# Turning each expert tile's rows on VectorE instead of TensorE, and rounding the first expert's weights on GpSimd

### What does this kernel compute?

```python
xn = layernorm(x)
# attention: 16 heads of 16, 128 features each
q_p, k_p = elu(q @ proj) + 1, elu(k @ proj) + 1
attn = (q_p @ (k_p.T @ v)) / (q_p @ k_p.sum() + 1e-8)
# 8 experts, the top 2 of each token, hidden size 1024
logits = xn @ Wr + br
weights = softmax(where(logits >= second_largest, logits, -inf))
h = gelu(xn @ W1[e] + b1[e])
out_e = h @ W2[e] + b2[e]
return x + (attn @ W_out.T + b_out) + sum_e(weights[:, e] * out_e)
```

### What was edited?

The rows of tiles 1 and up are loaded by four DMAs, each of which places a 64-feature strip of all tokens on 32 partitions as 32x32 squares, and a fifth that brings weights and numbers. VectorE turns every square in one transpose instruction between the second and the third pair of hidden chunks. The squares interleave features differently, so the rows of W1 are laid out to match. Tile 0 is loaded in that order of features by seven DMAs and still turned on TensorE. ScalarE and VectorE split the turned rows from SBUF instead of PSUM; the third output group uses the bank so freed, and a wait of `ffn1` goes. Full tiles compute the second layer's first six chunks for two token groups before the last two. In the last batch GpSimd also makes the rounded part of expert 0's weights, and VectorE's small routing steps come earlier.

```diff
-    Y_BANK = [NUM, DEN, F[3]]
+    Y_BANK = [NUM, DEN, WK[0]]
+        def load_first_rows():
+            sp.wait_ge(grow_free, 1)
+            for s in range(SUB):
+                for k in range(KT):
+                    sp.dma_start(grow[:, s, k * P:(k + 1) * P].rearrange("p (i a) -> p i a", a=32),
+                                 xg[s * P:(s + 1) * P, 0:D].rearrange("p (i k a) -> k p i a", k=KT, a=32)[k]).then_inc(grow_ld, 16)
+            sp.dma_start(grow[:, :, W_COL:W_COL + E + 8],
+                         xg[0:T, W_COL:W_COL + E + 8].rearrange("(s p) c -> p s c", p=P)).then_inc(grow_ld, 16)
+
         def load_rows(g, first):
             sp.wait_ge(grow_free, g + 1)
-            sp.dma_start(grow[:, :, :],
-                         xg[bass.ds(first, T), :].rearrange("(s p) c -> p s c", p=P)).then_inc(grow_ld, 16)
+            tile = xg[bass.ds(first, T), :]
+            for i in range(4):
+                sp.dma_start(gblk[32 * i:32 * i + 32, :, :, :].rearrange("b j k a -> b j (k a)"),
+                             tile[:, 64 * i:64 * i + 64].rearrange("(j b) c -> b j c", b=32)).then_inc(grow_ld, 16)
+            sp.dma_start(gtok[:, :, :],
+                         tile[:, W_COL:W_COL + E + 8].rearrange("(s p) c -> p s c", p=P)).then_inc(grow_ld, 16)
...
# TensorE
         def ffn1(...):
-            if m == 3 and not first:
-                pe.wait_ge(y_rdy, SUB * g + SUB)
         def tile(g, e, w, n=SUB):
             for m in range(MT):
                 ffn1(g, w, m, n)
-            rows_T(g + 1)
+            for chunks in (range(MT - 2), range(MT - 2, MT)):
+                for s in range(2):
+                    ffn2(g, w, s, chunks, outputs=SUB - n + 1 if s == n - 1 else 1)
             if n == SUB:
-                for s in range(n):
-                    ffn2(g, w, s)
-            else:
-                for chunks in (range(MT - 2), range(MT - 2, MT)):
-                    for s in range(n):
-                        ffn2(g, w, s, chunks, outputs=1 if s < n - 1 else SUB - n + 1)
+                ffn2(g, w, SUB - 1)
...
-        rows_T(1)
...
# ScalarE
         def rows_hi(g):
-            act.wait_ge(gx_full, g + 1)
+            act.wait_ge(gx_turned, g)
             for k in range(KT):
-                A(gxh[:, k, :], WK[k][:, 0:T], ACT.Copy).then_inc(gxh_rdy, 1)
+                A(gxh[:, k, :].rearrange("p (j b) -> p j b", b=32), gx32[:, :, k, :], ACT.Copy).then_inc(gxh_rdy, 1)
# final_iteration: the four weights_hi(0, 0, c) go; first_rows_hi() at u == 28 (rows_hi(0) was at 26)
...
# VectorE
+        def turn_rows(g):
+            dve.wait_ge(grow_ld, FIRST_ROWS_INC + ROWS_INC * g)
+            V.transpose(gx32[:, :, :, :].rearrange("p j k b -> p (j k b)"),
+                        gblk[:, :, :, :].rearrange("p j k a -> p (j k a)")).then_inc(gx_turned, 1)
         def tile(g, e, t, w, next_weights=False):
-            for q in range(MT // 2):
-                hidden_lo(g, q)
+            hidden_lo(g, 0)
+            hidden_lo(g, 1)
+            turn_rows(g + 1)
+            hidden_lo(g, 2)
+            hidden_lo(g, 3)
             finish(g, e, t, w, next_weights)
...
# GpSimd, after the last batch's rows are sent
+        def split_weights(c):
+            if c == 0:
+                pool.wait_ge(w1_ld, 16)
+                pool.wait_ge(kv_done, NT * NB)
+            if c == PIECES // 2:
+                pool.wait_ge(raw_ld, 16)
+            cols = slice(c * PIECE, (c + 1) * PIECE)
+            nc.gpsimd.tensor_copy(wh[0][:, cols], wraw[:, cols]).then_inc(wh_rdy, 1)
             pool.wait_ge(wh_rdy, c + 1)
             last = nc.gpsimd.tensor_tensor(wl[0][:, cols], wraw[:, cols], wh[0][:, cols].bitcast(F32), ALU.subtract)
```

More of the change, by code:

```diff
@@ L186, in build @@
     grow = sb_at("grow", [P, SUB, ROWW], F32, r_xin)
+    gblk = sb_at("gblk", [P, T // 32, KT, 32], F32, r_xin)
+    gtok = sb_at("gtok", [P, SUB, E + 8], F32, r_xin + 3 * KB)
+    gx32 = sb_at("gx32", [P, T // 32, KT, 32], F32, r_xin + 8 * KB)
     h32 = sb_at("h32", [P, MT, T], F32, r_wt)
@@ L300, in build @@
     gx_full = sem("gx_full")
+    gx_turned = sem("gx_turned")
     gxh_rdy = sem("gxh_rdy")
@@ L318, in build @@
     TURN = 2
+    FIRST_ROWS_INC = 16 * 7
+    ROWS_INC = 16 * 5
     STACK_INC = 16 * 12
@@ L454, in _ @@
         sp.wait_ge(sent, SENT_INC * NB)
-        load_rows(0, 0)
+        load_first_rows()
         sp.dma_start(wraw[:, 2048:4096], experts[0][:, 2048:4096]).then_inc(raw_ld, 16)
@@ L609, in project, with first_rows_T @@
             last.then_inc(proj_full, 1)
-        def rows_T(g):
-            pe.wait_ge(grow_ld, 16 * g + 16)
-            pe.wait_ge(grow_free, g + 1)
+        def first_rows_T():
+            pe.wait_ge(grow_ld, FIRST_ROWS_INC)
             for k in range(KT):
@@ L782, in final_iteration @@
                 if u == 27:
-                    rows_T(0)
+                    first_rows_T()
                 if u == 28:
@@ L846, in _, with ffn1 @@
         final_iteration(NB - 1)
-        def ffn1(g, w, m, n=SUB, first=False):
+        def ffn1(g, w, m, n=SUB):
             w1 = [t[w][:, 0:2048].rearrange("p (k h) -> p k h", k=KT) for t in (wh, wl)]
@@ L895, in ffn1_last @@
                 pe.wait_ge(feat, 32 * NB - 3 + m)
-            ffn1(0, 0, m, first=True)
+            ffn1(0, 0, m)
         pe.sem_inc(y_full, SUB)
@@ L1032, in state, with first_rows_hi, rows_hi @@
               scale=1.0 / DOWN).then_inc(state_rdy, 1)
-        def rows_hi(g):
-            act.wait_ge(gx_full, g + 1)
+        def first_rows_hi():
+            act.wait_ge(gx_full, 1)
             for k in range(KT):
                 A(gxh[:, k, :], WK[k][:, 0:T], ACT.Copy).then_inc(gxh_rdy, 1)
+        def rows_hi(g):
+            act.wait_ge(gx_turned, g)
+            for k in range(KT):
+                A(gxh[:, k, :].rearrange("p (j b) -> p j b", b=32), gx32[:, :, k, :], ACT.Copy).then_inc(gxh_rdy, 1)
         def iteration(b, first=False):
@@ L1104, in final_iteration @@
                     state(b)
-                if u == 23:
-                    weights_hi(0, 0, 0)
                 if u == 24:
                     copy_att(b, 0, ATT_LAST)
[L1109 to L1114, removed]
                 if u == 28:
+                    first_rows_hi()
                     copy_att(b, 1, ATT_LAST)
-                if u == 30:
-                    weights_hi(0, 0, 3)
         def weights_hi(e, w, c):
[L1122 to L1128, removed]
+            if c == 0:
                 act.wait_ge(raw_ld, 32 * e + 16)
@@ L1430, in residual, with first_rows_lo, first_rows_tokens @@
                             xres[:, 2 * i:2 * i + 2, :], ALU.add).then_inc(o_rdy, 1)
+        def first_rows_lo():
+            for k in range(KT):
+                dve.wait_ge(gxh_rdy, k + 1)
+                last = V.tensor_tensor(gxl[:, k, :], WK[k][:, 0:T], f32(gxh[:, k, :]), ALU.subtract)
+            last.then_inc(gxl_rdy, 1)
+        def first_rows_tokens():
+            V.tensor_copy(wnext[:, :, :], grow[:, :, W_COL:W_COL + E])
+            V.tensor_copy(inext[:, :], grow[:, :, TOK_COL]).then_inc(grow_free, 1)
+        def turn_rows(g):
+            dve.wait_ge(grow_ld, FIRST_ROWS_INC + ROWS_INC * g)
+            V.transpose(gx32[:, :, :, :].rearrange("p j k b -> p (j k b)"),
+                        gblk[:, :, :, :].rearrange("p j k a -> p (j k a)")).then_inc(gx_turned, 1)
         def rows_lo(g):
@@ L1435, in rows_lo @@
                 dve.wait_ge(gxh_rdy, KT * g + k + 1)
-                last = V.tensor_tensor(gxl[:, k, :], WK[k][:, 0:T], f32(gxh[:, k, :]), ALU.subtract)
+                last = V.tensor_tensor(gxl[:, k, :].rearrange("p (j b) -> p j b", b=32), gx32[:, :, k, :],
+                                       f32(gxh[:, k, :]).rearrange("p (j b) -> p j b", b=32), ALU.subtract)
             last.then_inc(gxl_rdy, 1)
         def rows_tokens(g):
-            dve.wait_ge(grow_ld, 16 * g + 16)
-            V.tensor_copy(wnext[:, :, :], grow[:, :, W_COL:W_COL + E])
-            V.tensor_copy(inext[:, :], grow[:, :, TOK_COL]).then_inc(grow_free, 1)
+            V.tensor_copy(wnext[:, :, :], gtok[:, :, 0:E])
+            V.tensor_copy(inext[:, :], gtok[:, :, TOK_COL - W_COL]).then_inc(grow_free, 1)
         def iteration(b, first=False, ahead=True):
@@ L1520, in final_iteration @@
                     blocks_5()
-                if 9 <= u < 14:
-                    first_tiles_of(u - 8)
+                if u == 9:
+                    first_tiles_of(1)
+                    first_tiles_of(2)
+                if u == 10:
+                    first_tiles_of(3)
+                    first_tiles_of(4)
+                    first_tiles_of(5)
+                if u == 11:
+                    first_tiles_of(6)
+                    first_tiles_of(7)
+                    first_tiles_of(8)
+                    short_blocks()
+                if u == 12:
+                    tile_table()
                 if u == 18:
@@ L1526, in final_iteration @@
```

(22 more changed lines are left out.)

### What did one profiled run look like?

The page is one execution under the profiler, slowest core; times in us unless marked ns, Lnnn a source line. Parts: engine busy times, 40 slices in busy tenths (PEclk is TensorE's granted clock), DMA queues, the critical chain, the costliest instruction groups (busy, mean ns, idle before and its releaser), DMA issues.

```text
span 719.9 us, 17721 instructions
## 1 busy us (share of the span) xinstructions
PE 698.1 (97%) x5632; PEld 616.8 (86%) x5633; DVE 491.1 (68%) x1281; ACT 477.8 (66%) x879; POOL 222.1 (31%) x165
## 2 busy tenths in 40 slices
PE   8899999999999998999999999999999999999995
PEld 4666777777776867599999999999999999999995
DVE  8889989898989879675457654455764444566442
ACT  5687978788888886974666644476664445676441
POOL 2313241415060504603432232232224222323222
PEclk9999999999999999999999999999999999999998
DMA  8856474747474647536446353243636223353321
GB/s 261 204 164 173 98 228 107 225 109 225 110 225 110 198 112 231 199 146 190 85 61 186 70 164 49 47 77 53 185 68 169 45 46 71 74 155 52 53 45 23
DMA packets 44037, 91.64 MB, mean 127 GB/s; under 512 B 6897, under 2 KB 30193, under 8 KB 41729
## 3 DMA queue, kind: packets, MB, share of 16 engines
q1 hardware_dynamic: 28258, 59.36, 29.7%
q0 software_dynamic: 13872, 18.75, 14.9%
q10 hardware_dynamic: 1872, 13.11, 5.0%
HBM read 39.32 MB, written 26.67 MB: 92 GB/s over the span
## 4 chain that ended last, share of the span: by engine, by line
PE 83%; DVE 7%; issue 3%; ACT 3%; SPq 1%; DMA 1%; POOLq 0%; DVEq 0%; ACTq 0%
PE F L481 11%; PE F L483 11%; PE F L482 11%; PE NUM L481 4%; PE NUM L482 4%; PE NUM L483 4%; PE DEN L555 4%; PE DEN L482 3%; PE DEN L481 3%; PE DEN L483 3%; PE F L543 3%; PE F L537 3%; PE WK L481 2%; PE WK L617 2%; PE WK L483 2%
## 5 line engine op out<-in xcount | busy, mean ns | idle before, releaser
L1164 ACT ACTIVATE h<-F,b1c 128x384 f32<-128x384 f32 x200 | 112.5, 575 | 155.2 <-PE F L483 147.1
L1830 POOL DMA_INDIRECT out<-ysb,icur x75 | 118.8, 1584 | 290.5 <-DVE ysb L1673 275.7
L1650 DVE TENSOR_TENSOR hl<-h,hh 128x768 fp32r<-128x768 f32 x100 | 95.8, 958 | 144.6 <-ACT hh L1168 144.4
L1009 ACT ACTIVATE e_ring<-F 128x512 f32<-128x512 f32 x256 | 146.1, 622 | 36.1 <-PE F L537 33.0
L481 PE MATMUL F<-gxh,wh 128*128 128x384 f32 (+1 forms) x400 | 128.8, 322 | 0.6 <-issue 0.5
L483 PE MATMUL F<-gxh,wl 128*128 128x384 f32 (+1 forms) x400 | 128.0, 320 | 0.0
L482 PE MATMUL F<-gxl,wh 128*128 128x384 f32 (+1 forms) x400 | 128.0, 320 | 0.0
L1771 POOL DMA_INDIRECT xg<-rows,slots x64 | 63.7, 996 | 174.7 <-PE F L537 142.0
L1408 DVE SCALAR_TENSOR_TENSOR kp<-F,e_ring 128x512 f32<-128x512 f32 x128 | 82.6, 680 | 11.7 <-PE DEN L555 6.1
L1408 DVE SCALAR_TENSOR_TENSOR qp<-F,e_ring 128x512 f32<-128x512 f32 x128 | 85.2, 683 | 5.4 <-ACT e_ring L1009 4.1
L1168 ACT ACTIVATE hh<-h 128x768 fp32r<-128x768 f32 x100 | 84.7, 847 | 3.3
(11 more groups left out here) (244 smaller groups left out, 1569.8 us busy)
## 6 DMA issues: line engine op xcount, KB each, us to landing
wraw<-experts ACTq DMA_DIRECT2D x12, 1024.0 KB, 6.4
grow<-xg SPq DMA_DIRECT2D x26, 408.0 KB, 3.3
Sk<-kdh SPq DMA_DIRECT2D x64, 128.0 KB, 2.4
Sq<-qdh SPq DMA_DIRECT2D x64, 128.0 KB
xin<-x SPq DMA_DIRECT2D x8, 512.0 KB
Sk<-kdl SPq DMA_DIRECT2D x32, 128.0 KB, 2.4
Sq<-qdl SPq DMA_DIRECT2D x32, 128.0 KB
xres<-x SPq DMA_DIRECT2D x8, 512.0 KB
```

Of the source, the lines that this page charges most:

```text
L1009: A(e_ring[:, u % 4, :], F[u % 4][:, :], ACT.Exp, bias=EXP_BIAS, scale=1.0 / DOWN).then_inc(exp_done, 1)
L1164: A(h32[:, m, :], F[m % 4][:, 0:T], ACT.Gelu, bias=b1c[:, w, m:m + 1]).then_inc(gelu, 1)
L1650: V.tensor_tensor(hl[:, 2 * q:2 * q + 2, :], h32[:, 2 * q:2 * q + 2, :], f32(hh[:, 2 * q:2 * q + 2, :]), ALU.subtract).then_inc(hl_rdy, 1)
L1830: pool.indirect_dma_start(out, bass.IndirectOffsetOnAxis(icur[:, s, :], 0), ysb[:, s, :], None, bounds_check=last_token, compute_op=ALU.ad ...
```

### How long did it take before?

| what | value |
|---|---|
| median of 3 runs | 721.08 us (721.05 to 722.2) |
| profiled execution, own time | 721.98 us |
| profiled execution, span | 719.9 us |
| granted TensorE clock, mean | 0.997 |
| busy: TensorE, VectorE, ScalarE, GpSimd | 97%, 68%, 66%, 31% of the span |
| VectorE busy, 325 to 700 us | 202.15 of 375 us |
| DMA engines' mean busy share, 325 to 700 us | 0.42 |
| load of one tile's rows (`grow<-xg`), issue to landing, median | 3.3 us |
| GpSimd, 1024 columns: copy, subtraction | 1263 ns, 2380 ns |
| VectorE, subtraction of 768 columns (`hl`) | 958 ns |

### What was predicted before the run?

The prediction took TensorE, busy 374.43 of 375 us, to bound the expert stage. From 721.1 us it took 15.5 for transposes and 2 for the last batch, and added 1 for late rows: 704.6 us, range 699 to 713.

### What happened to the run time?

The kernel now needs 1.3% less time.

The changed kernel takes 712.33 us (median of 4 runs, 711.9 to 712.84) against 721.07 us before (4 runs): 8.7 us less, ratio 0.9874, 95% interval 0.9862 to 0.9886. All runs in this document are fast ones. The profiled execution took 712.84 us, with a span of 710.4 us: 9.5 us less than the span of before.

The account below looks back on a forecast made before the run.

Parts of the forecast that it names:

- What bounds the kernel, and the price of the transposes: Expert stage: TensorE never waits, busy 374.43 of 375 us; removing six row transposes saves 0.57 to 0.66 us a tile.
- Twenty-five times that price, 15.5 us: Expert stage: 25 of the 26 turnings leave TensorE, saving 14.3 to 16.5 us, taken as 15.5 us.
- The replacement's cost: VectorE, busy about half of the expert stage, turns 128x768 in about 0.96 us, the cost of a subtraction that size.
- Late rows: Tile row loads in 256-byte pieces may take 8 us to land instead of 3.3, tight in short tiles; 1 us allowed.
- The second layer's new order covers the rounding that the transposes had helped to hide: Between a tile's layers: the second layer's new order covers the last chunks' rounding; no separate size given.
- The last batch, 2 us: Last batch: GpSimd takes ScalarE's weight rounding, against a possible stall from the first tile's 128-byte row pieces; net gain 2 us.

### Why was the prediction right in direction and too hopeful in size?

The forecast was 704.6 us (699 to 713); 712.33 us was measured. The time lies inside the range, but only just, and the one loss that the forecast had allowed for, rows that land late, did not occur. The runs told of below share the changed kernel with bounds checks on TensorE's register loads (716.2 us) and are compared with that. Point by point:

- *What bounds the kernel, and the price of the transposes.* The forecast took TensorE as the limit of the expert stage and 0.57 to 0.66 us for six transposes. Right for full tiles (384 rows): 15 of 17 became 0.56 to 0.67 us shorter, most of them from 17.61 to 16.96 us, and with six idle transposes put back such a tile took 17.60 us again. The rows from which the price was read, however, are those of a short tile (256 rows, as the 256 columns of its first layer's multiplies show), a kind that gained nothing.
- *Twenty-five times that price, 15.5 us.* This is the step that failed. Only full tiles paid: 10.4 us over 17 of them (and 0.65 us in the first tile), while the 7 short ones together became 0.8 us longer. A short tile's first layer takes TensorE 5.76 us, but ScalarE's GELU and rounding take 1.81 us for each of four pairs of chunks, because they run over 384 columns in short tiles too. TensorE arrived earlier at the second layer's fifth chunk and waited there up to 0.8 us. Before the change the transposes had filled just that wait. In all seven short tiles of the trace of before, VectorE's subtraction for the third pair starts 6.77 us behind the tile's first multiply; in five of them after the change it does so still, at 6.76 to 6.77 us. In one short tile of before, it ends at 362.51 us, and TensorE takes up the fifth chunk 0.1 us later:

```profile
361.55 0.96 DVE L1650 TENSOR_TENSOR hl<-h,hh 128x768 fp32r<-128x768 f32 x1 [0.86 <-ACT hh L1168]
362.62 0.33 PE L481 MATMUL NUM<-wh,hh 128*128 128x256 f32 x1
```

With ScalarE's work cut to 256 columns (which leaves out work that full tiles need), ordinary short tiles fell from 12.20 to 11.52 us and the kernel became 5.8 us faster; with six idle transposes put back on TensorE in every tile, ordinary short tiles kept their 12.20 us. **The main cause of the 8.7 us is the removal of the transposes where TensorE was the bound: 0.65 us in each of 17 full tiles, less what two of them lost, 10.4 us in all. ScalarE's fixed pace, which kept seven short tiles from gaining as much (4.6 us), is the main reason that it was not 15.**
- *Slack at an expert's first tile.* The forecast had no term for it. ScalarE and VectorE round the next expert's four weight pieces after such a tile's last chunk. With TensorE sooner, this chain ends last: in one such place VectorE's last subtraction of weights ended at about 383.8 us, while the next tile's first multiply had started at 383.71. ScalarE issues the following weights' load only then, and its first GELU came 1.57 us behind TensorE's start, instead of 1.06 us before the change. Two short tiles lost 0.4 us, and two full ones gained 0.3 to 0.4 us instead of 0.65. That TensorE's earlier arrival is the cause is shown by the run with the idle transposes put back: the two short tiles fell from 12.77 and 12.74 to 12.31 and 12.35 us. (With the bounds checks these tiles took about 0.2 us more than the 12.59 and 12.57 us of the changed kernel.) The turning is not what lengthened the chain: with the turning cut to a sixth of its size, no tile changed by more than 0.03 us.
- *The replacement's cost.* 0.96 us was forecast for VectorE's turning of 128x768 and 0.97 us measured. Section "3.8 The reshape front-end and per-opcode configuration" of the Trainium skill's page "Vector Engine (DVE) Microarchitecture Reference" has the transpose sustain one element per cycle per lane; the trace agrees in so far as the turning costs what a plain subtraction of that size does (0.96 us).
- *Late rows.* The fear that 256-byte pieces land too late, with 1 us allowed, did not come true. VectorE was not idle before any of the 25 turnings, so none waited for its rows. In one short tile the turning started at 360.15 us and the loads had been issued from 353.20 to 355.11 us: they landed in less than the 8 us feared. The first tile's rows, in 128-byte pieces, did not stall the last batch either: TensorE turned them at 294.65 us without a wait.
- *The second layer's new order covers the rounding that the transposes had helped to hide.* True of the last pair of chunks, and of full tiles. In short tiles the third pair, needed 1.44 us after the second layer's start, was the one not ready.
- *The last batch, 2 us.* The forecast had the rounding of the first expert's weights moved from ScalarE to GpSimd shorten the last batch by 2 us. Up to the first tile's second chunk it came close, with 1.7 us, counted from an instruction of the batch before. (The chunk's absolute times, 301.48 and 302.49 us, say only 1.0 us, because the changed kernel's profiled execution was 0.7 us late before the last batch began.) With ScalarE relieved, the chain of that stretch lies on TensorE throughout. The first tile's own removed transposes added 0.65 us. But only 0.6 us of both was left at the second tile's first multiply. VectorE turned and split the second tile's rows only after its first two outputs, and TensorE waited 1.4 us; from the first tile's last multiply to the second tile's first it took 1.5 us longer than before. The forecast had no term for this turning's place. With the turning put ahead of the second expert's weights on VectorE the wait fell to 0.6 us. Another 0.2 us went between the second chunk and the first tile's second layer. There VectorE's first `hl` subtraction ran beside a GpSimd addition, and took 1.42 us instead of 0.96; with the bounds checks added, which alter nothing else there, it took 1.78 us, and this stretch was 0.6 us longer than before the change. The 1.7 us belongs to all edits of the last batch together, VectorE's earlier routing steps too. No run separates GpSimd's share: with the rounding put back on ScalarE the kernel took 718.66 us, 2.5 us more, but there ScalarE also waited for the weights' load, which now comes behind the seven loads of the first tile's rows, and TensorE ran at half its clock for some 3 us after standing idle for 1.96 us.

Spans by these parts: 10.4 us from full tiles, less 0.8 us in short ones and 0.2 us at the start and the end, give 9.5 us; the medians differ by 8.7 us. The start's share holds the 0.6 us gained up to the second tile and the 0.7 us by which the execution was late.

### What carries over to other kernels?

Work removed from a busy engine is worth its time only in those iterations where no other engine's chain is nearly as long; price it by kind of iteration, not by their number. An engine at 66% of the span can still set the pace of the short ones, above all if it works at full size on part-filled tiles. A busy TensorE hid this here: the input of its fifth chunk was ready only 0.1 us before it was used, and that is a second bound that has just been met. And where a producer moves to another in-order engine, place both it and what follows it ahead of the work that the consumer does not need.

### What did the runs show of the hardware?

- Small pieces cost little here. The row loads moved the same bytes in 43,168 more packets, while queue q1's share went from 29.7% of 719.9 us to 33.6% of 710.4 us on 16 engines: about 0.40 ms of engine time more, or 9 ns a packet, an estimate from these shares. The Trainium skill's page "DMA: Bandwidth & Descriptors", section "Why small descriptors are slow (HBM only)", names a fixed overhead of about 3 cycles a packet. The small price per packet measured here does not contradict that; no run here counts the cycles.
- A bounds check on three register loads of TensorE at each boundary between experts cost 3.9 us in all, up to 0.9 us a boundary. The 21 instructions that check last 18 ns each in the trace, so how they come to 0.9 us a boundary is not shown.
- VectorE's subtraction was slower while GpSimd added. The first tile's first `hl` subtraction took 0.96 us before the change, when GpSimd's addition of 128x1024 values had ended. After the change it overlapped that addition by 0.6 us and took 1.42 us; with an overlap of 1.0 us (the changed kernel with bounds checks) it took 1.78 us, with 0.4 us (the same with the smaller turning) 1.25 us. The changed kernel:

```profile
303.88 2.38 POOL L1790 TENSOR_TENSOR xres<-xres,bo_bc 128x1024 f32<-128x1024 f32 x1
305.64 1.42 DVE L1677 TENSOR_TENSOR hl<-h,hh 128x768 fp32r<-128x768 f32 x1 [5.56 <-ACT hh L1171]
```

- GpSimd rounded 128x1024 float32 values in 1.04 us, where 1.3 us had been forecast, but subtracted as many in 2.38 us. Its rounding was as fast as ScalarE's, which took 1.06 to 1.12 us a piece when it was put back there:

```profile
293.27 1.05 POOL L1842 CAST wh<-wraw 128x1024 fp32r<-128x1024 f32 x1
294.40 2.38 POOL L1844 TENSOR_TENSOR wl<-wraw,wh 128x1024 fp32r<-128x1024 f32 x1
```
